# Compressed interaction network on one core: the half tile of layer 2 moved to its front, the drain of layer 0 one split unit later, one gather moved

**Profiler page.** The page is one execution under the profiler, slowest core; times in us unless marked ns, Lnnn a source line. Parts: engine busy times, 40 slices in busy tenths (PEclk is TensorE's granted clock), DMA queues, the critical chain, the costliest instruction groups (busy, mean ns, idle before and its releaser), DMA issues.

```text
span 645.0 us, 6277 instructions
## 1 busy us (share of the span) xinstructions
PE 602.3 (93%) x1990; PEld 366.7 (57%) x1990; DVE 543.7 (84%) x526; ACT 329.0 (51%) x382; POOL 493.4 (76%) x307
## 2 busy tenths in 40 slices
PE   0277999999999999999999999999999999999998
PEld 0034556665665666565666666566656666666453
DVE  2336998989899898989899898989898998999540
ACT  4132646455546546555555556555565465465213
POOL 6765889898988888898979888898979875656220
PEclk9978999999999999999999999999999999999899
DMA  7489998989987585877767685877776776802000
GB/s 232 130 234 273 229 245 197 244 210 272 244 270 208 178 226 175 218 238 203 212 207 192 201 222 165 229 206 204 236 213 185 205 207 190 257 0 71 0 1 0
DMA packets 59881, 122.97 MB, mean 191 GB/s; under 512 B 40024, under 2 KB 43096, under 8 KB 47597
## 3 DMA queue, kind: packets, MB, share of 16 engines
q1 hardware_dynamic: 53748, 117.67, 65.6%
q0 software_dynamic: 5120, 1.29, 1.8%
q10 hardware_dynamic: 980, 3.63, 1.6%
HBM read 120.58 MB, written 1.97 MB: 190 GB/s over the span
## 4 chain that ended last, share of the span: by engine, by line
PE 26%; POOL 26%; issue 19%; ACT 9%; SPq 8%; DVE 6%; DMA 5%; ACTq 0%; POOLq 0%
PE acc L691 23%; POOL z_lo L322 15%; POOL looked_up L311 11%; DMA pair_x<-x_scratch 4%; ACT z_hi L509 4%; ACT hidden L487 4%; DVE whole L609 3%; SPq L398 3%; SPq L362 2%; DVE z L609 2%; SPq L370 2%; DVE zp L609 1%; PE zp L773 1%; ACT direct L487 1%; PE acc L719 1%
## 5 line engine op out<-in xcount | busy, mean ns | idle before, releaser
L322 POOL TENSOR_TENSOR z_lo<-z,z_hi 128x1024 fp32r<-128x1024 f32 x142 | 339.8, 2395 | 92.4 <-ACT z_hi L509 89.6
L691 PE MATMUL acc<-whole,w_whole 128*128 128x512 f32 (+1 forms) x542 | 253.5, 602 | 0.0
L509 ACT ACTIVATE z_hi<-z 128x1024 fp32r<-128x1024 f32 x142 | 150.4, 1059 | 189.1 <-DVE z L609 149.9
L609 DVE TENSOR_TENSOR whole<-field_x,hidden 128x1024 f32<-128x1024 f32 x144 | 162.7, 1146 | 48.1 <-ACT hidden L487 41.9
L311 POOL DMA_INDIRECT looked_up<-in_table,rows_all x160 | 152.8, 955 | 31.3 <-issue 27.3
L691 PE MATMUL acc<-z_hi,w_hi 128*128 128x512 f32 (+1 forms) x442 | 171.6, 469 | 0.1
L691 PEld LDWEIGHTS acc<-whole,w_whole 128*128 128x128 f32 (+1 forms) x542 | 102.0, 191 | 105.9 <-issue 98.9
L691 PE MATMUL acc<-z_lo,w_hi 128*128 128x512 f32 (+1 forms) x442 | 141.1, 401 | 8.7 <-DVE z_lo L618 5.0
L691 PE MATMUL acc<-z_hi,w_lo 128*128 128x512 f32 (+1 forms) x442 | 138.4, 394 | 0.0
L609 DVE TENSOR_TENSOR z<-field_x,hidden 128x1024 f32<-128x1024 f32 x112 | 134.9, 1204 | 0.0
L691 PEld LDWEIGHTS acc<-z_hi,w_hi 128*128 128x128 f32 (+1 forms) x442 | 84.4, 191 | 51.5 <-issue 34.8
(11 more groups left out here) (46 smaller groups left out, 150.2 us busy)
## 6 DMA issues: line engine op xcount, KB each, us to landing
field_x<-x_scratch SPq DMA_DIRECT2D x80, 512.0 KB, 6.5
field_x<-x_scratch SPq DMA_DIRECT2D x160, 256.0 KB, 7.1
pair_x<-x_scratch SPq DMA_DIRECT2D x15, 1170.0 KB
pair_x<-x_scratch SPq DMA_DIRECT2D x17, 468.0 KB
pair_x<-x_scratch SPq DMA_DIRECT2D x16, 234.0 KB
field_x<-in_w ACTq DMA_DIRECT2D x2, 1280.0 KB, 9.4
looked_up<-in_table,rows_all POOLq DMA_INDIRECT x160, 5.8
x_scratch<-looked_up SPq DMA_DIRECT2D x32, 40.0 KB
```

The lines of the kernel that those rows point to most:

```text
L322: nc.gpsimd.tensor_tensor(z_lo[at, LO.slot(s.c, unit), 0:unit.n], z[at, Z.slot(s.c, unit), 0:unit.n], z_hi[at, HI.slot(s.c, unit), 0:unit. ...
L509: nc.scalar.activation(z_hi[at, slot, 0:unit.n], src, ACT.Copy).then_inc(hi_ready, 1)
L609: nc.vector.tensor_tensor(dst, x, h, ALU.mult).then_inc(ready, 1)
L691: done = nc.tensor.matmul(dst, w[at, k], v[at, k], start=start and k == 0, stop=stop and k == unit.n - 1)
```

**Timings so far.**

| what | value |
|---|---|
| median of 3 runs | 646.42 us (645.12 to 646.51) |
| the profiled execution: its time, its span | 646.77 us, 645.0 us |
| granted TensorE clock, mean | 0.987 |
| busy: PE, DVE, POOL, ACT | 602.3, 543.7, 493.4, 329.0 us |
| POOL `z_lo` of 128x1024 (L322) | x142, mean 2395 ns |
| POOL gather (L311) | x160, mean 955 ns |
| ACT `z_hi<-z` and `z_hi<-zp` of 128x1024 (L509) | mean 1059 ns, 1026 ns |
| ACT `hidden` and `direct` of 64x512 (L487) | mean 650 ns, 686 ns |

**Reference program.**

```python
def _cin(x, Ws, bs):                  # x: 512 x 39 x 16
    h, outs = x, []
    for i, (W, b) in enumerate(zip(Ws, bs)):
        Wr = W.reshape(39, h.shape[1], 128)
        z = jnp.einsum('bfd,bgd->bfgd', x, h)
        cur = relu(jnp.einsum('bfgd,fgl->bld', z, Wr) + b[None, :, None])
        if i != n - 1:
            h, direct = cur[:, :64], cur[:, 64:]
        else:
            direct = cur
        outs.append(direct)
    return jnp.concatenate(outs, axis=1).sum(-1)
...
h = jnp.concatenate([z, dense_ctx], axis=1)
h = jnp.maximum(h @ W_top1 + b_top1, 0.0)
h = jnp.maximum(h @ W_top2 + b_top2, 0.0)
y = h @ W_top3
```

**Modification.** In layer 2 the unit H moves from the seventh place to the first, and waits only for the lower half of `hidden2`, for which a semaphore is added; the flag `first` stays on the first N unit. `DRAIN[0]` goes from the unit with index 3 of layer 2 (the first D, in the old order) to index 6 (the second S, in the new order). The second S unit of layer 1 has no gather behind it any more, and the last S unit of layer 2 has two. `SUMS_OF_LAST` stays at the same unit; `LAST_SUMS0` goes from the second D to the S behind it.

```diff
-KINDS = {1: "NSDSNSDSNN", 0: "SDSN", 2: "NNSDNSHDSNN"}
+KINDS = {1: "NSDSNSDSNN", 0: "SDSN", 2: "HNNSDNSDSNN"}
...
-    units[0].first = units[-1].last = True
+    next(u for u in units if u.kind != "H").first = units[-1].last = True
...
-SUMS_OF_LAST = 3
-LAST_SUMS0 = 7
-DRAIN = {2: 4, 0: 3}
+SUMS_OF_LAST = 4
+LAST_SUMS0 = 8
+DRAIN = {2: 4, 0: 6}
 AHEAD_GATHERS = 7
-GATHERS_AFTER = (1, 1, 1, 1, 1, 2, 1, 1, 1)
+GATHERS_AFTER = (1, 0, 1, 1, 1, 2, 1, 1, 2)
...
             def to_hidden(layer, dst, src):
...
-                relu(dst[lo], src[lo], cin_b_sb[lo, layer:layer + 1])
+                low = relu(dst[lo], src[lo], cin_b_sb[lo, layer:layer + 1])
+                if layer == 1:
+                    low.then_inc(hidden2_low_ready, 1)
                 relu(dst[HIDDEN:P], src[lo], cin_b_sb[lo, layer:layer + 1]).then_inc(hidden_ready[layer], 1)
...
-                    if unit.first and unit.layer == 2:
+                    if unit.kind == "H":
 
                         if s.c >= 1:
                             sum_layers01(s.c - 1)
                             sum_layer2(s.c - 1)
+
+                        dve.wait_ge(hidden2_low_ready, s.c + 1)
+                    if unit.first and unit.layer == 2:
                         dve.wait_ge(hidden_ready[1], s.c + 1)
```

More of the change, by code:

```diff
@@ L270, in build @@
         x_in_psum = sem("x_in_psum")
+        hidden2_low_ready = sem("hidden2_low_ready")
         hidden_ready = [sem("hidden1_ready"), sem("hidden2_ready")]
```

**Outcome.** Change in run time: -1.1%.

The changed kernel took 639.21 us (median of 4 runs, 637.54 to 641.30) against 646.46 us; the ratio is 0.9893 with a 95% interval of 0.9866 to 0.9919. It is faster by 7.2 us. The profiled execution took 641.30 us, with a span of 639.5 us; it was the slowest of the four.

What follows compares the result with a forecast made beforehand. The prediction took PE as the bound, full but for two waits a step for POOL's low parts. 14 x (0.36 + 0.16) = 7.3 us and some tenths in the last step gave 639.0 us, 635.5 to 643.0 in 8 of 10.

Steps and rivals of the forecast that it cites:

- The bound: Steady steps: PE is full except two waits for POOL's low parts, 28 in all, at most 10 us to win.
- Layer 1's wait: PE's wait for POOL's low part of layer 1's last S unit goes whole, 0.36 us a step.
- What clears it: Layer 1: half product moved, DVE 0.6 us earlier; with one gather gone, POOL's last low part about 1 us earlier.
- Layer 2's wait: PE's wait for POOL's low part of layer 2's last S unit loses only 0.16 of its 0.36 us.
- a drain which cost nothing there: Layer 2, ahead of the last S unit: if the drain costs nothing, the time is 636 us.
- The sum: Whole run: 14 x (0.36 + 0.16) = 7.3 us won, and some tenths in the last step, giving 639.0 us.
- The tenths forecast for the last step: Last step: some tenths of a us won beyond the 7.3 us of the 14 steps.
- The way to slower: Layer 2: drain delays last S unit's high part 1.1 us beyond forecast; about 657 us; slower had chance 0.05.

**Why the prediction came out at the measured time.**

The main cause of the 7.2 us is that PE no longer waits for POOL's low part of the last S unit of layer 1, and waits less for that of layer 2. A step fell from 35.83 to 35.29 us; with the drain of layer 0 put behind the last S unit, so that neither wait is left, it was 35.06 us. Against that floor the kernel before lost 0.77 us a step and the changed one 0.23.

- The bound. The prediction took PE as full but for these two waits, 0.36 us each, 0.72 us together. That holds nearly: without both, a step was 0.77 us shorter, and in the changed kernel 86% of the chain of waits is PE. In some steps PE also waited 0.16 us for DVE's low part of the second D unit of layer 2, which the prediction left out.
- Layer 1's wait, forecast to go whole: it went. The weight loads stand 0.46 us apart there, where one came 0.93 us after the last.
- What clears it. The prediction credited the half tile, said to bring all later products on DVE 0.6 us forward, and the gather together. The two together did what was forecast: POOL began the last low part of layer 1 about 1 us earlier, 8.26 us after the weight load of the step's half product (309.00 - 300.74) where it had been 9.31 (312.69 - 303.38). But they are not both needed. With the half tile put back in the middle of layer 2, and the drain and the gather left moved, that low part began after 8.31 us (307.73 - 299.42), the step was 35.28 us and the time 638.04 us, no slower than the whole change. With the gather alone put back it was 35.38 us and 642.00 us. With neither the gather nor the drain moved, only the half tile, that low part began after 8.88 us (309.95 - 301.07), the step was 35.47 us and the time 642.75 us. So the early half tile, the part of the change that needed a new semaphore, gives nothing beside the other two. This step of the prediction, which counted on the half tile for 0.6 us of the 1 us, was wrong, and it didn't show in the sum, since each of the two suffices, or nearly. The gather's move by itself was not run.
- Layer 2's wait, forecast to lose 0.16 us of 0.36: with the drain at its old place and the rest of the change kept, a step was 0.18 us longer. The reason is the forecast one too: drain, D's high part and the last S unit's high part follow each other on ACT without a gap. The remark that a drain which cost nothing there would give 636 us was tried by moving it behind that unit: 636.73 us.
- The drain by itself. Moved alone in the kernel before, it gave nothing: 646.71 us, step 35.82 us. PE then waited 0.18 us less in layer 2 and 0.19 us more in layer 1, as POOL's first low part of layer 1 waits for DVE and not for POOL's queue. The trace of the kernel before shows a closed round of work in each step that leaves out the drain: DVE starts layer 2's first N unit at 320.71 and works without a pause up to the next layer 1's first S product (335.49); ACT makes its high part (336.78); POOL makes four low parts with three gathers between them (337.91 to 350.95); PE finishes layer 1, its drain writes `hidden2`, and DVE starts that N unit again at 356.54, one step of 35.83 us later. The half tile and the moved gather stood in this round, the drain of layer 0 did not. The prediction added the two waits as if each could be won alone. Layer 1's can be (0.36 us a step with the half tile's move), layer 2's gave something only because layer 1's was cleared at the same time. The chain of waits of the kernel before did run through the drain in each step, and was no proof that the drain set the step.
- The sum. It took 28 waits for these two in each of 14 steps, 14 x 0.52 = 7.3 us; only the ten steady steps have both. The profiles give 0.54 us in ten steady steps, and more in the first two (0.6 and 0.8 us). But the last two full steps, where POOL has no gathers left, took 35.10 and 35.11 us before, and 35.30 and 35.31 us after: they had next to no wait to lose, and the drain's new place made one (with the drain at its old place and the rest of the change kept they took 35.08 and 35.06 us). From the first half product to the last but one the two profiles differ by 500.59 - 494.09 = 6.50 us, so the sum was 0.8 us too large in the steps. The tenths forecast for the last step did not come: from the half product ahead of it to its own it took 39.00 us in both profiles. The start differs from profile to profile: the first half product came at 87.98 us before and 89.00 us after, and between 86.87 and 90.64 us in the eight profiles of this case, so the two profiled executions differ by 5.5 us in their spans (645.0 and 639.5 us). That the median is within 0.2 us of the forecast is luck: it is closer than the runs themselves agree, which lie between 637.54 and 641.30 us.
- The way to slower: the drain delays the last S unit's high part in full, by 1.1 us. This forecast 657 us. The drain does stand ahead of that high part, but D's high part, next behind the drain, began 4.45 us after DVE began the second S unit's product (327.28 - 322.83), before 4.17 us (330.01 - 325.84): later by 0.28 us only. ACT had waited 0.95 us for DVE at that place, and the second S unit's high part no longer waits for the drain.

**What to carry to other kernels.**

Where one engine is full but for short waits, read what a wait costs from the spacing of its own instructions, and ask of each wait whether it would only move to the next one. Two waits in one loop can be won together where one of them alone gives nothing (here the one in layer 2), and two remedies for the same wait don't add up: undo the parts one at a time before keeping the costlier one. An ACT drain that nobody needs soon belongs behind the work that the full engine waits for, here the last high part of the layer.

**What the runs showed of the hardware.**

The last step differs by up to 2 us from profile to profile, by TensorE's clock. The kernel before and the changed kernel took 39.00 us from the half product ahead of their last step to the last one, the changed kernel with only the drain of layer 0 put back at its old place took 36.95 us. The granted clock fell in this stretch in four of the eight profiles, and in these it took 38.98 to 39.01 us; in the other four it took 36.93 to 37.42 us. The windows of that step, first the changed kernel, then the one with the drain back:

```profile
590.00:597.00 7.00, 7.00 (x26) 4.70 (x25) 2.80 (x4) 0.50 (x1) 2.65 (x2) 1.00 0.00 0
597.00:604.00 7.00, 7.00 (x13) 2.43 (x12) 4.59 (x5) 2.86 (x4) 0.00 (x0) 0.80 0.00 0
604.00:611.00 7.00, 7.00 (x18) 3.94 (x17) 6.97 (x8) 3.29 (x4) 4.76 (x2) 0.71 0.00 0
```

```profile
597.00:604.00 7.00, 7.00 (x16) 2.65 (x16) 5.02 (x6) 3.20 (x5) 0.17 (x1) 1.00 0.00 0
604.00:611.00 7.00, 6.32 (x23) 3.80 (x22) 6.96 (x7) 3.74 (x4) 4.59 (x2) 1.00 0.00 1
```

The timeline of PE shows what lay ahead of the fall, the small products of the top layer on 16 rows, and its price; the changed kernel, then the one with the drain back:

```profile
600.44 1.12 PE L739 MATMUL x_psum<-field_x 16*128 16x512 f32 x2
601.35 1.91 PE L739 MATMUL spare<-field_x 16*128 16x512 f32 x2
603.19 5.24 PE L697 MATMUL acc<-whole,w_whole 128*128 128x512 f32 x6
```

```profile
600.01 1.02 PE L739 MATMUL x_psum<-field_x 16*128 16x512 f32 x2
600.87 1.02 PE L739 MATMUL spare<-field_x 16*128 16x512 f32 x2
601.82 2.84 PE L697 MATMUL acc<-whole,w_whole 128*128 128x512 f32 x6
```

The same six matmuls take 5.24 us at the lower level, 1.2 GHz, and 2.84 us at 2.4 GHz; the means of 0.80 and 0.71 are stretches of both. The Trainium skill, "TensorE: Matmul & The Clock Gate", section "What's actually happening", names these two levels, and the rows agree: the six matmuls and what follows them start 4.50 us apart in the first case (603.19 to 607.69) and 2.28 us apart in the second (601.82 to 604.10). The order of the work is the same in both kernels there, so the fall says nothing of the change. What decides between a fall and none is not shown. It can shift a run by 2 us whatever the steps take, and so the steps were compared above beside the medians.
